# Sums of |w3| moved behind the third copy of an FFN unit, and two weight forms of the third product exchanged

## What was changed

In units below 32 the sums of positions 0, 1 and 2 now stand together behind the third copy (and the first sigmoid); those of position 3 stay. Of the third product's first half, p1's weights now go to the place that comes free first and are loaded first; p5's go to the place that p1 had. The waits for the second half's loads follow the places.

```diff
-PLACE = ({"p1": 0, "p5": 5, "p2": 1, "p6": 3, "p3": 6, "p7": 2, "p4": 4},
+PLACE = ({"p1": 5, "p5": 0, "p2": 1, "p6": 3, "p3": 6, "p7": 2, "p4": 4},
          {"p1": 7, "p5": 0, "p2": 5, "p6": 1, "p3": 6, "p7": 2, "p4": 3})
@@ sync_program
             sy.wait_ge(S["p4"], 84)
-            f_load(0, "p5")
+            f_load(0, "p1")
...
             hid_first(0)
             hid_first(2)
             sy.wait_ge(S["p4"], 86)
-            f_load(0, "p1")
+            f_load(0, "p5")
...
-            for p, freed in (("p5", "p1"), ("p2", "p5"), ("p6", "p2"), ("p3", "p3"), ("p7", "p7"), ("p4", "p6")):
+            for p, freed in (("p5", "p5"), ("p2", "p1"), ("p6", "p2"), ("p3", "p3"), ("p7", "p7"), ("p4", "p6")):
@@ scalar_program
                     x_turned(15)
-                if g < 32:
-                    gam3_jobs(g, 0)
                 e_copy(g, 1, "p5", bank_y(g))
-                if g < 32:
-                    gam3_jobs(g, 1)
                 e_copy(g, 2, "p6", bank_x(g))
...
                 if w1u:
                     sigmoid(g, 0, 0, "c11")
                 if g < 32:
-                    gam3_jobs(g, 2)
+                    for pos in range(3):
+                        gam3_jobs(g, pos)
                 if prev1:
                     sigmoid(g - 1, 1, None, "p4")
```

## The program it belongs to

```python
def _quantize(w):
    gamma = jnp.mean(jnp.abs(w))
    return jnp.clip(jnp.round(w / (gamma + EPS)), -1.0, 1.0)
def _bitlinear(x, w):
    return jnp.matmul(x, _quantize(w).T)
x1 = _bitlinear(x, w1)            # w1, w2: 5632 x 2048
x2 = _bitlinear(x, w2)
hidden = jax.nn.sigmoid(x1) * x2
return _bitlinear(hidden, w3)     # w3: 2048 x 5632
```

## Baseline

| what | us |
|---|---|
| device time, median of the runs | 2684.64 |
| lowest run | 2668.74 |
| profiled execution, own time | 2676.48 |
| its span on the slowest core (core 7) | 2674.9 |
| TensorE matmuls, busy | 2572.4 (96%) |
| VectorE busy | 1638.3 (61%) |
| ScalarE busy | 942.0 (35%) |
| first matmul of unit 0, first of unit 88 | 1014.0, 2116.1 |

### One profiled run, no edit

How to read it: one execution, slowest core, us unless ns; L and a number is a source line. 1 busy time by engine, 2 the same in 40 slices (tenths; PEclk the granted TensorE clock), 3 DMA queues, 4 the chain that set the end, 5 groups by cost and what they waited for, 6 DMA issues and landing times.

```text
span 2674.9 us, 40501 instructions; the slowest of 8 cores (2653.4 to 2674.9 us)
## 1 busy us (share of the span) xinstructions
PE 2572.4 (96%) x12772; PEld 1198.0 (45%) x12772; DVE 1638.3 (61%) x2404; ACT 942.0 (35%) x2010; POOL 479.2 (18%) x740
## 2 busy tenths in 40 slices
PE   4999999999999997999999999999999999999997
PEld 2444444455545543444344444444444444444443
DVE  5122112344468677656566888888888578835666
ACT  0245333466546665554544222222222100001111
POOL 2100000000145452111111111121111111101112
PEclk9999999999999999999999999999999999999999
DMA  9888899899992664777675556655556889976775
GB/s 215 195 266 244 218 236 242 216 230 217 214 191 65 212 207 164 228 226 224 202 231 165 177 160 185 177 168 178 153 171 189 252 248 236 229 249 238 260 261 197
DMA packets 207775, 557.47 MB, mean 208 GB/s; under 512 B 39888, under 2 KB 95696, under 8 KB 182864
## 3 DMA queue, kind: packets, MB, share of 16 engines
q1 hardware_dynamic: 80208, 271.19, 29.7%
q10 hardware_dynamic: 59328, 181.69, 21.7%
q0 software_dynamic: 68032, 102.00, 21.2%
HBM read 524.12 MB, written 81.00 MB: 226 GB/s over the span
## 4 chain that ended last, share of the span: by engine, by line
PE 81%; DMA 10%; issue 3%; POOL 2%; DVE 2%; ACT 1%; ACTq 0%; SPq 0%; DVEq 0%; POOLq 0%
PE bank L1436 33%; PE bank L1442 19%; PE bank L1341 17%; PE bank L1319 8%; DMA g<-w 5%; PE bank L1396 4%; DMA WV<-wv 1%; DMA w3f<-w3set 1%; DMA xstg<-x 1%; DMA y_scr<-vout 1%; POOL sm L572 1%; POOL sm L511 1%; DMA Vb<-v_scr 1%; PE bank L1375 0%; ACT g L763 0%
## 5 line engine op out<-in xcount | busy, mean ns | idle before, releaser
L1436 PE MATMUL bank<-xf,wset 128*128 128x512 f16 x4928 | 1073.6, 380 | 29.7 <-ACT et L770 20.4
L1436 PEld LDWEIGHTS bank<-xf,wset 128*128 128x128 bf16 x4928 | 482.1, 98 | 619.3 <-issue 47.1
L1442 PE MATMUL bank<-fo,hf 128*128 128x512 fp8e4 x2464 | 534.0, 380 | 7.6 <-DMA fo<-w3f 6.3
L770 ACT ACTIVATE et<-bank 128x512 f32<-128x512 f32 x312 | 184.9, 593 | 794.6 <-PE bank L1442 405.4
L1341 PE MATMUL bank<-xT,wring 128*128 128x512 f16 x2048 | 447.9, 379 | 0.0
L1442 PEld LDWEIGHTS bank<-fo,hf 128*128 128x128 f16 x2464 | 241.4, 98 | 299.9 <-issue 10.6
L586 POOL DMA_DIRECT2D hs<-ht x176 | 147.9, 840 | 873.4 <-DVE ht L1148 582.1
L1341 PEld LDWEIGHTS bank<-xT,wring 128*128 128x128 bf16 x2048 | 198.9, 98 | 233.4
L669 ACT ACTIVATE gslot<-gslot 128x1024 f32<-128x1024 f32 x176 | 185.5, 1054 | 234.3 <-DMA gslot<-w 224.4
L1319 PE MATMUL bank<-WV,xT 128*128 128x512 bf16 x1024 | 229.1, 385 | 20.9 <-DMA WV<-wv 12.2
L1145 DVE TENSOR_TENSOR ht<-bank,et 128x512 f16<-128x512 f32 x132 | 90.9, 689 | 129.1 <-PE bank L1436 93.4
(11 more groups left out here) (117 smaller groups left out, 2324.5 us busy)
## 6 DMA issues: line engine op xcount, KB each, us to landing
raw<-w SPq DMA_DIRECT2D x112, 1024.0 KB, 6.0
gslot<-w ACTq DMA_DIRECT2D x176, 512.0 KB, 7.2
g<-w ACTq DMA_DIRECT2D x176, 256.0 KB, 4.5
hf<-hs ACTq DMA_DIRECT2D x60, 704.0 KB, 11.5
wring<-wqk POOLq DMA_DIRECT2D x64, 512.0 KB, 9.0
hs<-ht POOLq DMA_DIRECT2D x176, 128.0 KB, 4.3
fo<-w3f SPq DMA_DIRECT2D x14, 1408.0 KB, 10.3
xstg<-x SPq DMA_DIRECT2D x16, 1024.0 KB, 10.7
```

Source lines behind the costliest of these rows:

```text
L770: nc.scalar.activation(eslot(g, x)[:], bank[:], AF.Copy).then_inc(S[("e1", "e5", "e2")[x]], 1)
L1436: mm = nc.tensor.matmul(bank[:], W[:, o:o + 128], X[:, 512 * k:512 * (k + 1)], start=(first and k == 0), stop=(k == 7), skip_group_check=True)
L1442: mm = nc.tensor.matmul(bank[:], H[:, 128 * k:128 * (k + 1)], F[:, 512 * k:512 * (k + 1)], start=(first and k == 0), stop=(k == MP - 1), s ...
```

## Timing with the edit

Change in run time: +2.7%.

| what | before | after |
|---|---|---|
| device time, median (us) | 2684.64 | 2746.43 |
| lowest run (us) | 2668.74 | 2742.12 |
| profiled execution, own time (us) | 2676.48 | 2742.12 |
| its span on the slowest core (us) | 2674.9 (core 7) | 2740.6 (core 4) |
| ratio of after to before, 95% interval | | 1.0274 [1.0251, 1.0296] |

The kernel became 2.7% slower. Executions in which a die ran at a lower clock (two of five, of either kernel) are left out of the ratios, but not of the medians.

The account below looks back on a forecast made before the run. TensorE was taken to bound the kernel where the change acts. From 2676 us, 20 for copy waits and 5 for weights came off and 50 of new stalls were added: about 2701 us, slower by 1%, range 2655 to 2740.

Parts of the forecast that it names:

- the batch would hold the next unit's first copy back: ScalarE's batch of sums, starting 7.8 us into a unit, must let the next copy 0 end by 17.4 us.
- a chain of two loads in a row: ScalarE's batch: two loads plus 2.4 us of work, 11.4 us against a window of 8 to 9; 50 us added.
- the predicted 50: TensorE's new stalls before copy 0: about 1.7 us for each of 31 units, 50 us added.
- the old waits of 20 us: TensorE, units 1 to 31: 20.4 us in 13 waits, from sums ahead of copy 1 or 2; 20 us taken off.
- The cost of the clock: TensorE's matmuls behind stalls: the prediction has no term for a slower clock, pricing matmuls at 0.218 us each.
- the gain on weights: Third product: 5 us taken off its one wait of 6.3 us for weights.
- p1's weights were what the third product waited for: Third product: p1's weights come early, p5's are needed 4.8 us later, so 5 of 6.3 us go.
- The rival: ScalarE's batch: loads land in 3.5 us, it fits its window, only gains remain, 2652 us; no separate chance given.

## Review

### Why the prediction had the direction right and the size wrong

The main cause: with the sums of |w3| gathered behind the third copy, ScalarE, which works in order, stands at a sum whose load is late while the first copy of the next unit (copy 0; a unit is a set of seven products, 56 matmuls) waits behind it, and TensorE waits for that copy. The loads come late because loads of slabs of w1 and w2, 1 MB each, are issued by SyncE into the same moments. With the slabs loaded to an eighth the changed kernel took 1.0013 of the time before instead of 1.0274; with the loads for the sums left out, 0.9921; with the move of the sums alone and the weight forms as before, 1.0262.

- **That the batch would hold the next unit's first copy back, and by its waits for loads: right.** Without the loads TensorE's idle time ahead of these matmuls fell from 71.3 to 5.5 us. It is not the work on ScalarE: the 176 sums took 110.4 us there and 110.8 in the full change.
- **That a chain of two loads in a row, at 4.7 us each, would stall three units of four by 2 to 3 us, 50 us in all: wrong, and this is the step whose mechanism failed.** The sum took one load time for every load. In truth 104 of the 176 loads were issued with no slab load in flight and took 3.4 us in the median, and 72 beside one took 6.4 us, up to 10.1. What was measured is 16 stalls of 4 us, mostly one for every two units, in step with the slab loads. With the slabs loaded to an eighth, the chain still there, 4.9 us of waits were left between 1100 and 1390 us, against 42.0 with whole slabs. The 64.8 us of waits, all for copy 0, are 53.8 more than stood there before: that this is close to the predicted 50 is luck.
- **That the old waits of 20 us stood at copies 1 and 2 and would go: right for less than half.** Only 9.3 of the 20.4 us stood there, and they did go. The other 11.0 us already stood at copy 0, where the change puts more sums ahead. So this term was 11 us too large, and waits for copies went up by 44 us in all where the prediction had 30.
- **The cost of the clock was put at nothing, and this is the largest part of the miss in time.** Behind 14 of the 16 stalls TensorE ran slower; behind the one read closely it ran for almost 4 us at 1.2 instead of 2.4 GHz (weight loads 0.42 to 0.43 us apart instead of 0.218), the granted clock of the stretch fell from 0.99 to 0.93, and the same 4928 matmuls took 23.7 us longer. This term alone lifts the predicted 2701 us to 2725; with the 14 us by which the waits for copies were taken too low, 2739, and without most of the gain on weights 2743, where the profiled execution took 2742.12. The Trainium skill's page "TensorE: Matmul & The Clock Gate", section "HAM oscillation — how this bites in real kernels", describes this pattern: a wait for data between bursts of matmuls lets the clock fall, so that the next burst starts slow, each time anew. The trace agrees for those 14 stalls, with the spacing just given; at two others the clock stayed up.
- **That p1's weights were what the third product waited for, and 5 us of it would go: wrong.** The wait stands behind 88 matmuls of p1, p5, p2 and p6 and 22 of p3: it is p7's, and was 5.2 us after as against 6.3 before. The exchange of the two weight forms alone measured 0.9984 of the time before, with the wait still 5.7 us long.
- **The rival, that faster loads would leave only the gains at 2652 us:** loads did get faster in the median (4.5 to 3.9 us), but not to the 3.5 us that the rival asked for, and the late ones decide. Loads left out altogether gave 2655 us, so the bound of that rival was well placed, and its condition wasn't met.

The Trainium skill, "DMA: Bandwidth & Descriptors", section "Issuing engines are not separate DMA queues", says that loads issued by different engines share the same DMA engines and interleave. The runs agree: shrinking SyncE's loads brought ScalarE's in time (waits for these loads fell from 140.5 to 91.2 us over the whole run). Whether the late load loses by sharing bandwidth alone or by its place behind a slab's packets was not tried.

### What to carry to other kernels

When work that waits for loads is moved on an engine that works in order, price the stall not by the median time to landing but by the slowest loads, and look in the timeline for what other queue issues large transfers at that moment. The period of the stalls points to the transfer; a run with that transfer made small shows whether it is the cause. In the old order a sum that waited 5.16 us for its load had the copy right behind it, and TensorE lost 1.09 us; in the batch a wait of 6.62 us had two more sums and a sigmoid between it and the copy, and TensorE lost 4.96 us. And wherever a change adds regular stalls of TensorE, add the slower matmuls behind each stall to the sum: here that was 23.7 of 65.7 us, over a third of the loss.

### What the runs showed of the hardware that was not expected

A load of 256 KB that landed in 2.5 us at best and 3.9 in the median took 9.0 us from issue to use when issued 0.22 us behind a load of 1 MB of another queue, at a mean of only 185 GB/s over the stretch: average DMA load says little about the slowest transfer. And a short stall can cost a clock drop where a longer one costs none: 56 matmuls behind a stall of 1.98 us took 13.93 us (granted clock 0.57 in the first 4 us), but 112 behind one of 3.25 us took 24.33 us, which is full speed (1.00).
